# A later second square, an earlier rescaling and a value tile moved from slot 22 to slot 18 in an attention kernel

## The diff under test

The second square goes from the end of slot 9 to the end of slot 11, and the variance, which reads it, from the end of slot 11 to that of slot 13. The two rescalings go from slots 24 and 25 to slots 23 and 24; gamma and beta stay at the end of slot 25. Of the eight value tiles, slot 18 takes two instead of one, slot 20 two as before, and slot 22 one instead of two.

```diff
-    (9, END, "rowsum", 0, CUR), (10, END, "qk", 1, NEXT), (11, END, "var", 0, LAST), (12, END, "v", (1, 2), NEXT),
-    (13, MID, "maxrow", 2, CUR), (14, END, "qk", 2, NEXT), (16, END, "qk", 3, NEXT),
-    (17, END, "rowsum", 1, CUR), (18, END, "v", (3, 1), NEXT), (20, END, "v", (4, 2), NEXT),
-    (21, MID, "maxrow", 3, CUR), (22, END, "v", (6, 2), NEXT), (24, END, "qk", 4, NEXT),
+    (9, END, "rowsum", 0, CUR), (10, END, "qk", 1, NEXT), (12, END, "v", (1, 2), NEXT),
+    (13, MID, "maxrow", 2, CUR), (13, END, "var", 0, LAST), (14, END, "qk", 2, NEXT), (16, END, "qk", 3, NEXT),
+    (17, END, "rowsum", 1, CUR), (18, END, "v", (3, 2), NEXT), (20, END, "v", (5, 2), NEXT),
+    (21, MID, "maxrow", 3, CUR), (22, END, "v", (7, 1), NEXT), (24, END, "qk", 4, NEXT),
...
-CENTRE, SQUARES = {(8, 2): (0,), (9, 2): (1,)}, {(9, 4): (0, 1)}
+CENTRE, SQUARES = {(8, 2): (0,), (9, 2): (1,)}, {(9, 4): (0,), (11, 4): (1,)}
 SPREAD = (17, 2)
-RESCALE, AFFINE = {(24, 2): (0,), (25, 2): (1,)}, {(25, 4): (0, 1)}
+RESCALE, AFFINE = {(23, 2): (0,), (24, 2): (1,)}, {(25, 4): (0, 1)}
```

## The computation

```python
qkv = einsum('balc,adc->bald', xa, W_in) + b_in      # 256 -> 768 channels
scores = einsum('balhd,bamhd->bahlm', q * dh**-0.5, k)   # 8 heads, dh = 32
attn = softmax(scores, axis=-1)
o = einsum('bahlm,bamhd->balhd', attn, v)
o = einsum('balc,adc->bald', o, W_out) + b_out
y = o + xa
mu = mean(y, axis=-1); var = mean((y - mu) ** 2, axis=-1)
y = (y - mu) * rsqrt(var + EPS) * gamma + beta
```

## Where the time went without the edit

| | before |
|---|---|
| median of 3 runs | 4231.94 us |
| the profiled execution: its time / its span | 4233.46 us / 4231.6 us |
| granted TensorE clock, share of full speed | 0.99 |
| busy: TensorE / GpSimd / VectorE / ScalarE | 98% / 91% / 78% / 64% |
| ScalarE idle ahead of the squares (L501, 64 of them), until VectorE's centring (L624) | 70.6 us |
| ScalarE idle ahead of gamma and beta (L504, 64 of them), until VectorE's rescaling (L627) | 68.6 us |

### Profiler output for the unedited kernel

One profiled execution on the slowest core, in us unless ns is written; L12 is line 12 of the kernel. 1 busy time (PEld: TensorE's weight loads), 2 busy tenths in 40 slices (PEclk: granted clock), 3 DMA queues, 4 the chain that ended last, 5 costly groups with the idle time before them and its releaser, 6 DMA issues.

```text
span 4231.6 us, 62442 instructions
## 1 busy us (share of the span) xinstructions
PE 4131.3 (98%) x23200; PEld 2379.5 (56%) x23200; DVE 3307.9 (78%) x3333; ACT 2709.2 (64%) x4868; POOL 3839.7 (91%) x1865
## 2 busy tenths in 40 slices
PE   8999999999999999999999999999999999999997
PEld 5555555555555555555555555555555555555552
DVE  6777887777887788877778877878777788778774
ACT  4666666666666666666666666666666666666664
POOL 3999999999999999999999999999999999999996
PEclk8999999999999999999999999999999999999997
DMA  5323334323343233343332432333432324323321
GB/s 168 81 71 71 80 86 101 84 73 87 77 101 96 71 71 82 85 100 91 81 76 74 100 96 72 70 84 83 116 89 70 77 70 101 96 75 70 82 71 45
DMA packets 173198, 356.57 MB, mean 84 GB/s; under 512 B 32992, under 2 KB 72032, under 8 KB 172896
## 3 DMA queue, kind: packets, MB, share of 16 engines
q1 hardware_dynamic: 172896, 352.58, 34.1%
HBM read 77.21 MB, written 38.27 MB: 27 GB/s over the span
## 4 chain that ended last, share of the span: by engine, by line
PE 81%; DVE 9%; POOL 3%; ACT 3%; issue 2%; DMA 0%; SPq 0%; POOLq 0%; ACTq 0%; DVEq 0%
PE ps_s L674 22%; PE ps_o L702 20%; PE ps_m L689 18%; PE ps_x L767 7%; PE ps_x L748 5%; DVE row_neg L643 5%; POOL sums L446 3%; PE ps_x L778 3%; ACT probs L523 2%; DVE y L624 2%; PE ps_x L726 1%; PE ps_x L732 1%; PE ps_x L756 1%; DVE parts L560 1%; DVE inv_sum L591 1%
## 5 line engine op out<-in xcount | busy, mean ns | idle before, releaser
L446 POOL TENSOR_TENSOR sums<-sums,probs 128x1024 f32<-128x1024 f32 x1280 | 3037.4, 2412 | 107.6 <-ACT probs L523 105.3
L523 ACT ACTIVATE probs<-ps_s 128x512 f32<-128x512 f32 x4096 | 2285.8, 598 | 1237.4 <-PE ps_s L674 1227.8
L643 DVE TENSOR_REDUCE row_neg<-ps_m 128x1 f32<-128x1024 f32 x2048 | 2439.1, 1213 | 727.5 <-PE ps_m L689 723.3
L674 PE MATMUL ps_s<-q_stack,k_stack 98*128 98x512 f32 x4096 | 1581.8, 443 | 50.4 <-ACT probs L523 42.1
L674 PEld LDWEIGHTS ps_s<-q_stack,k_stack 98*128 98x128 f32 x4096 | 732.7, 188 | 778.8 <-issue 355.7
L689 PE MATMUL ps_m<-k_stack,q_stack 96*128 96x512 f32 x4096 | 1136.2, 398 | 6.1 <-DVE row_neg L643 3.2
L702 PE MATMUL ps_o<-probs,v 128*32 128x512 f32 x8192 | 993.0, 603 | 0.0
L446 POOL TENSOR_TENSOR sums<-probs 128x512 f32<-128x512 f32 x512 | 738.1, 1472 | 244.8 <-ACT probs L523 244.7
L689 PEld LDWEIGHTS ps_m<-k_stack,q_stack 96*128 96x128 f32 x4096 | 773.4, 190 | 193.3 <-DVE row_neg L643 28.1
L702 PEld LDWEIGHTS ps_o<-probs,v 128*32 128x32 f32 x8192 | 214.6, 109 | 447.6 <-issue 406.1
L748 PE MATMUL ps_x<-attn,wo 128*128 128x512 f32 x500 | 253.5, 598 | 0.8 <-DVE attn L595 0.8
(11 more groups left out here) (102 smaller groups left out, 2074.1 us busy)
## 6 DMA issues: line engine op xcount, KB each, us to landing
q_stack<-parts SPq DMA_DIRECT2D x256, 256.0 KB, 4.1
k_stack<-parts SPq DMA_DIRECT2D x256, 256.0 KB, 4.4
scratch<-in_x SPq DMA_DIRECT2D x32, 1024.0 KB, 5.7
q_stack<-parts SPq DMA_DIRECT2D x256, 128.0 KB, 4.4
k_stack<-parts SPq DMA_DIRECT2D x256, 128.0 KB, 4.0
y<-in_x SPq DMA_DIRECT2D x32, 1024.0 KB, 5.0
scratch<-stat_q SPq DMA_DIRECT2D x256, 128.0 KB, 2.7
out_y<-y SPq DMA_DIRECT2D x32, 1024.0 KB, 6.9
```

Source lines behind the costliest of these rows:

```text
L446: pool.tensor_tensor(acc, first, probs[:, u % PRING, cols], ALU.add).then_inc(summed, 1)
L523: act.activation(probs[:, u % PRING, j * HALF:(j + 1) * HALF], ps_s[:, j % 2, :], ACT.Exp, scale=SCALE).then_inc(exp_done, 1)
L643: dve.tensor_reduce(row_neg[:, step % 2, c:c + 1], ps_m[:, c % 2, :], mybir.AxisListType.X, ALU.max, negate=True).then_inc(chunk_maxed, 1)
L674: pe.matmul(ps_s[:, j % 2, :], k_stack[0:ROWS, s // 2, j, t * P:(t + 1) * P], q_stack[0:ROWS, s // 2, s % 2, j, :], start=True, stop=True) ...
```

## A guess before measuring

TensorE, busy 98% of the span, was taken to set the end. From 4232 us, 36 us for removed waits for exponentials and 8 us for the value tile were subtracted, giving 4188 us, range 4173 to 4208.

## Timing with the edit

The kernel now needs 2.6% more time.

The changed kernel takes 4345.05 us (median of 4 runs, 4334.37 to 4349.35) against 4232.06 us: ratio 1.026, 95% interval 1.024 to 1.028. It is slower by 113 us; 4188 us was forecast.

A forecast was written before the change was run, and what follows sets the result against it.

The forecast's parts named there:

- Which waits TensorE has: TensorE waits for late exponentials in slots 10 and 26, 0.49 + 0.66 = 1.15 us a turn; removing both saves 36 us.
- The second square at the end of slot 11: ScalarE is idle 2.18 us at the end of slot 11, so a square of 1.06 us fits there.
- The value tile: A second tile in slot 18 nearly free; slot 22's chunk matmuls gain 12 us at most, 8 us counted.
- With the rescalings a slot earlier, the two gamma-and-beta passes follow one another: Both passes run during TensorE's weighted sums and row sums, removing slot 26's wait of 0.66 us a turn.
- The way to a slower time: Slot 11's square delays slot 12's exponentials by 1.06 us, the variance adds as large a wait: 4262 us; slower, chance 0.03.

## Looking back

### Why the prediction was wrong

The forecast was 4188 us, within 4173 to 4208, and the kernel took 4345.05 us.

**Which waits TensorE has.** It was said that TensorE loses 1.15 us a turn behind ScalarE's late square and late gamma and beta (0.49 and 0.66 us). Right: its waits for exponentials went from 42.1 to 8.3 us in all. Both were even undersized: slots 9 to 13 became 0.68 us shorter, and slot 26 0.92 us.

**The second square at the end of slot 11.** It was said to fit into ScalarE's idle time there. Right: it took 1.09 us and the exponentials behind it still waited 0.44 us for TensorE.

**The value tile.** A second tile in slot 18 was said to be nearly free, and slot 22 to gain about 0.26 us a turn. From the scores of slot 18 to those of slot 22 took 14.75 us before and 14.73 us after; slots 22 and 23 went from 7.26 to 6.86 us, a gain of 0.40 us. With the rescalings alone put back the kernel took 4202.92 us, 1.11 us a turn less than before (129.17 us); 0.49 + 0.26 = 0.75 us had been counted for the square and the tile. This step was right and undersized.

**The step that failed: "With the rescalings a slot earlier, the two gamma-and-beta passes follow one another".** The rescaling's own duration stands nowhere in the sum, as if it were 1.22 us wherever the operation is. That duration belonged to its old place: the end of slot 24 lies in a gap of 1.34 us in which GpSimd waits for the first exponentials of the next step. In the profile before:

```profile
676.60 1.22 DVE L627 TENSOR_TENSOR y<-y,scratch 128x1024 f32<-128x1024 f32 x1
677.64 6.06 POOL L446 TENSOR_TENSOR sums<-probs 128x512 f32<-128x512 f32 x4 [1.34 <-ACT probs L523]
```

At the end of slot 23 GpSimd is in a run of adds on the sums, and the rescaling, with two inputs in SBUF, is held until the run ends: 5.14 us. This is the main cause of the outcome. It was shown from both sides: with the rescalings alone put back 4202.92 us, and with them left at slots 23 and 24 but one tile of adds taken from GpSimd, so that its run ended 0.7 us ahead, 1.22 us for the rescaling and 4203.92 us. With the first rescaling one slot earlier still it was held 7.92 us and the kernel took 4404.87 us.

**What the hold costs.** VectorE's row maxima come late, TensorE stands 2.02 + 0.33 us a turn, and then its clock is at half for 6.8 us. Slot 25, in which all this lies, grew by 5.96 us; less the 0.92 us gained in slot 26, moving the rescalings costs 5.05 us a turn (133.11 against 128.06 us). With eight repeats of a score matmul, whose results are not used, filling that wait the clock stayed at full and a turn took 130.83 us, so at least 2.28 us of the 5.96 us are the clock, and at most the other 3.7 us the hold. In balance: +5.05 - 1.11 = +3.94 us a turn, over the 30 turns with the hold 118 us, against 116 us between the two spans.

**The way to a slower time.** It was looked for in the square and the variance, with 4262 us and a chance of 0.03. Nothing was lost there. The real one was visible in the profile before: the same operation took 1.22 us ahead of GpSimd's adds, 1.89 us among short ones, and at the worst 14.7 us. That worst case lies in the last turn with heads to compute, where GpSimd is the engine behind:

```profile
L627 DVE TENSOR_TENSOR y<-y,scratch x64: 1215/1550/14722, 289.1 to 4224.7; 128x1024 f32<-128x1024 f32 x64
```

```profile
4137.82 23.33 POOL L446 TENSOR_TENSOR sums<-sums,probs 128x1024 f32<-128x1024 f32 x10
4161.09 6.95 POOL L446 TENSOR_TENSOR sums<-probs 128x512 f32<-128x512 f32 x4
```

```profile
4147.52 16.94 DVE L627 TENSOR_TENSOR y<-y,scratch 128x1024 f32<-128x1024 f32 x2
```

The first line gives the shortest, median and longest of the 64 rescalings in ns. The rescaling issued at 4147.52 us ran for 14.72 us, to 4162.24 us, and the run of ten adds ended at 4161.15 us: the same hold, in the trace of before.

The Trainium skill, in SBUF — State Buffer, section "Who interferes with whom", says that a VectorE instruction with two SBUF inputs contends with a GpSimd instruction that reads SBUF. This trace agrees, with 5.14 against 1.22 us. The Trainium skill, in the same page's section "Summary: rules for kernel authors", says that of two such instructions the second to issue fully blocks until the first finishes. The measurements here go further: at 5.14, 7.92 and 14.72 us the rescaling waited through 2, 3 and 6 adds of 2.4 us, to the end of the run. The Trainium skill's section "Who interferes with whom" also says that DMA never contends with a compute engine. This case agrees: with the DMA share at 1.02 the rescaling took its 1.22 us.

### What to carry to other kernels

Before moving a VectorE operation with two SBUF inputs, look at what GpSimd does at the new place: its duration is that of the place, and the longest of its instances, 14.7 us here, tells what it can become. An operation on an engine that is off the critical path can be the costliest to move, when TensorE waits on what stands behind it. A standstill of TensorE such as the 2.02 us here is to be priced with the half clock behind it: filling the wait gave back 58 of the 113 us lost.

### What the runs showed of the hardware

- VectorE's operation on two SBUF tensors wasn't let in between GpSimd's in-place adds at slots 22 and 23, but between the short adds from `probs` alone (1.88 us instead of 1.22 us), and between in-place adds in slot 3 (2.18 us), where GpSimd's next add then took 3.37 instead of 2.36 us. In one turn of the kernel with one tile of adds less it was held in slot 3 too, for 7.04 us. Among in-place adds it was held where the next add's exponentials had ended before the running add began (by 0.03 us in that turn, by 2.6 us in slot 23), and let in where they ended 0.19 us or more after; among the short adds this did not hold. Which of the two engines gives way is not settled by the order of issue alone.
- The half clock came behind a standstill of 1.96 to 2.02 us in all 30 turns of the changed kernel, for 6.8 us. With the rescalings alone moved the standstill was 1.54 to 1.66 us, and the half clock came in 19 of 30 turns, for 3.4 us. With the same wait filled by repeats it never came between 100 and 4200 us.
- Eight more matmuls a turn, placed ahead of TensorE's wait, made the changed kernel 58 us faster (4287.47 against 4345.05 us).
